# TensorE starts a group of eight edge tiles when both of its quads are ready

## What was changed

For the first tile of a window TensorE waits for both quads of the window; for the fifth tile it waits for nothing more. `quad_summed` still rises once after each quad.

```diff
                     for j in range(WINDOW):
                         q, s = 2 * w + j // QUAD, (w * WINDOW + j) % UNROLL
                         if j % QUAD == 0:
-                            if name in SCALED:
-                                pe.wait_ge(quad_scaled, n0 - quads_before(SCALED[0]) + q + 1)
-                            else:
-                                pe.wait_ge(quad_members, n0 + q + 1)
-                                pe.wait_ge(quad_landed[name][q % QRING], quad_there(name, q))
+                            if name in SCALED and j == 0:
+                                pe.wait_ge(quad_scaled, n0 - quads_before(SCALED[0]) + q + 2)
+                            elif j == 0:
+
+                                for at in (q, q + 1):
+                                    pe.wait_ge(quad_members, n0 + at + 1)
+                                    pe.wait_ge(quad_landed[name][at % QRING], quad_there(name, at))
                         into = half[:, 0:width] if j == 0 else half[:, bass.ds(slots[j - 1], width)]
                         ins = mm(into, onehot[:, s, :], rows[:, s, 0:width], start=False, stop=True, skip_group_check=True)
                         if j % QUAD == QUAD - 1:
                             ins.then_inc(quad_summed, 1)
```

## What the kernel has to compute

```python
# L0, three times: mean over neighbours, then two dense products
msg_sum = jax.ops.segment_sum(h[src], dst, num_segments=N_NODES)
# L1: attention; weights per edge and head
out = jax.ops.segment_sum(xt[row] * alpha[..., None], col, num_segments=n)
# L2: four Runge-Kutta stages, edges taken both ways (a pass forward, a pass backward)
def f(y):
    return jax.ops.segment_sum(y[src3] * e3, dst3, num_segments=N)
# L3: one row of h_all per (source, edge type), scaled by an edge weight
agg = jax.ops.segment_sum(h_all[src, etypes] * norm, dst, num_segments=x.shape[0])
```

## The kernel as it stood

| | |
|---|---|
| median of 3 runs | 20395.77 us |
| profiled execution, its time | 20578.56 us |
| its span | 20576.7 us |
| granted TensorE clock, mean | 0.621 |
| PE busy | 9923.1 us, 48% |
| DVE busy | 6081.3 us, 30% |
| ACT busy | 2692.3 us, 13% |
| POOL (GpSimd) busy | 13390.4 us, 65% |
| L450, the gathers of the sum passes but the attention pass | 10560 gathers (6160 + 3520 + 880), 971 to 977 ns each |
| chain that ended last, largest entries | POOL rows L450 24%, PE ps L1085 6% |

### One profiled run, no edit

One profiled execution on the slowest core, in us unless ns is written; L12 is line 12 of the kernel. 1 busy time (PEld: TensorE's weight loads), 2 busy tenths in 40 slices (PEclk: granted clock), 3 DMA queues, 4 the chain that ended last, 5 costly groups with the idle time before them and its releaser, 6 DMA issues.

```text
span 20576.7 us, 135910 instructions
## 1 busy us (share of the span) xinstructions
PE 9923.1 (48%) x41175; PEld 7027.6 (34%) x41176; DVE 6081.3 (30%) x10030; ACT 2692.3 (13%) x4455; POOL 13390.4 (65%) x13147
## 2 busy tenths in 40 slices
PE   5305444444377755444444444344444444449644
PEld 2203333333333344333333333333333333334333
DVE  8401111111267655222222222222222222236322
ACT  0001011111055531110100101010110011000010
POOL 5876666766766686666666666666666666640465
PEclk8655555555588767555555555555555555559755
DMA  1111121211233323112121121211212112126312
GB/s 32 10 15 47 47 45 46 44 49 46 32 86 86 64 41 98 46 46 45 46 49 46 46 46 46 49 46 46 46 46 49 46 46 46 46 35 283 146 46 45
DMA packets 590981, 1145.42 MB, mean 56 GB/s; under 512 B 256087, under 2 KB 323295, under 8 KB 564694
## 3 DMA queue, kind: packets, MB, share of 16 engines
q0 software_dynamic: 420480, 761.05, 17.8%
q1 hardware_dynamic: 166339, 375.59, 5.1%
q10 hardware_dynamic: 3600, 1.51, 0.0%
HBM read 827.39 MB, written 308.00 MB: 55 GB/s over the span
## 4 chain that ended last, share of the span: by engine, by line
POOL 30%; another core or an unknown queue 23%; issue 20%; PE 13%; DVE 6%; DMA 4%; ACT 3%; ACTq 0%; DVEq 0%; POOLq 0%; SPq 0%
POOL rows L450 24%; PE ps L1085 6%; POOL list_f L434 5%; PE ps L1187 3%; ACT work L508 3%; DVE onehot L755 2%; DMA rows<-table,rows_F 2%; DVE rows L769 1%; DMA rows<-table,rows_R 1%; PE ps L1138 1%; POOL list_r L434 1%; PE ps L1091 1%; PE ps L1157 1%; DVE ADM L851 0%
## 5 line engine op out<-in xcount | busy, mean ns | idle before, releaser
L1085 PE MATMUL ps<-rows,onehot 128*128 128x128 f32 (+1 forms) x22880 | 5256.5, 402 | 7585.1 <-DVE rows L769 3951.1
L450 POOL DMA_INDIRECT rows<-table,rows_F x6160 | 6016.6, 977 | 3058.4 <-issue 1771.9
L1085 PEld LDWEIGHTS ps<-rows,onehot 128*128 128x128 f32 x22880 | 4625.3, 296 | 8673.4 <-issue 7380.2
L450 POOL DMA_INDIRECT rows<-table,rows_R x3520 | 3427.8, 974 | 1622.6 <-issue 1000.9
L508 ACT COPY work<-ps 128x1188 f32 x1430 | 1643.3, 1149 | 15744.6 <-remote 8643.5
L755 DVE TENSOR_TENSOR onehot<-iota,list_F 128x512 f32<-128x512 f32 x1980 | 1283.6, 690 | 5861.8 <-ACT work L508 3323.7
L1074 PE MATMUL ps<-naught 128*128 128x396 bf16 x4290 | 1563.6, 497 | 1536.1 <-issue 1535.2
L450 POOL DMA_INDIRECT rows<-rel_table,rows_F x880 | 854.1, 971 | 1262.1 <-DMA rel_table<-list_R 856.9
L434 POOL DMA_INDIRECT list_f<-list_F,work x850 | 1066.2, 1254 | 401.5 <-issue 258.6
L434 POOL DMA_INDIRECT list_r<-list_R,rows_R x850 | 1121.0, 1319 | 258.9 <-issue 258.9
L461 POOL DMA_INDIRECT rows<-gat_table,rows_F x880 | 904.0, 1027 | 496.2 <-DVE work L591 251.4
(11 more groups left out here) (202 smaller groups left out, 5620.8 us busy)
## 6 DMA issues: line engine op xcount, KB each, us to landing
rel_table<-list_R SPq DMA_DIRECT2D x196, 1024.0 KB, 3.9
rows<-table,rows_F POOLq DMA_INDIRECT x6160
gat_rows<-rows SPq DMA_DIRECT2D x220, 264.0 KB
rows<-gat_rows SPq DMA_DIRECT2D x220, 264.0 KB
rows<-table,rows_R POOLq DMA_INDIRECT x3520
rows<-gat_table,rows_F POOLq DMA_INDIRECT x880
rows<-rel_table,rows_F POOLq DMA_INDIRECT x880
list_f<-list_F,work POOLq DMA_INDIRECT x850
```

What stands on the lines that cost most here:

```text
L450: pool.indirect_dma_start(out=rows[:, t % UNROLL, 0:FEAT], out_offset=None, in_=from_table, in_offset=bass.IndirectOffsetOnAxis(ap=rows_of ...
L1085: ins = mm(into, onehot[:, s, :], rows[:, s, 0:width], start=False, stop=True, skip_group_check=True)
```

## Timing with the edit

The kernel became slower: 20607.43 us (median of 4 runs, 20601.31 to 20617.87) beside 20404.11 us (4 runs of before, 20375.64 to 20440.47), a ratio of 1.01 with a 95% interval of 1.0087 to 1.0113. That is 203 us more, 1.0%. The granted clock of TensorE over the whole span rose from 0.621 to 0.666.

A forecast was written before the change was run, and what follows sets the result against it. The prediction took GpSimd's gathers to bound the sum passes; some 480 delays at 1.5 us each added 700 us to the kernel before, giving 21,100 us, range 20,600 to 21,700.

The forecast's parts named there:

- The sum passes are bound by GpSimd, which issues the gathers.: In the sum passes, GpSimd's gathers set the pace: 0.95 us plus 0.30 us issue each, 5.0 us a quad.
- 16.4 ms: Time of all sum passes, over which delays at one per 34 us were counted, giving some 480.
- The undisturbed gather pass: Without delays, the first quad is summed about 11.5 us after its gathers, 3.5 us left, the second about 6.5; nothing stalls.
- lead of 15 us: In the sum passes, GpSimd waits for quad q summed only before gathering quad q+4; some 10 us were unused.
- Delays of the pipeline: In the sum passes, late copies hold up VectorE and GpSimd; some 480 at 1.5 us each would cost 700 us.
- three cases: Late ScalarE copies in the stretch read, with the change costing some 6 us, about 0 and 2 us.
- GpSimd's remote stalls: 234 in 8000 us, one per 34 us; this rate was taken for the frequency of pipeline delays.
- The other side that the prediction named: GpSimd's own stalls refill the lead, absorbing all; fewer TensorE waits, near 20,350 us; chances 0.05 faster, 0.15 same.

## Review

### Why the prediction was right in its direction and wrong in its cause and size

The main cause of the measured loss of 203 us lies in the attention pass. In it, the one sum pass of thirteen whose rows are loaded by SyncE's queue and not gathered by GpSimd, a window is paced by a closed loop (ScalarE's copy of the window before, VectorE's one-hots, VectorE's scaling of the second quad, TensorE's matmuls, next copy). The change put the first quad's matmuls inside this loop. The pass's 110 windows took 6.85 us each instead of 5.10 us, 190 us together. With the joint wait in this pass alone the kernel was 179 us slower (ratio 1.0082); with it in the other twelve passes alone the ratio was 0.9999.

Step by step:

- "The sum passes are bound by GpSimd, which issues the gathers." This is the step that failed. It holds for twelve of the thirteen. In the attention pass GpSimd gathers nothing for the sums and TensorE is on the chain that sets the pace, which a stretch of the timeline or of the chain of waits inside that pass would have shown: 556.4 us for 110 windows are 5.10 us per window of two quads, where a window of eight gathers takes 10. The sum counted this pass as one more gather pass: its 16.4 ms match thirteen times 1.26 ms, while the twelve gather passes took 15.1 ms and this one 0.56 ms. All stretches that the prediction rested on were of the passes of the third layer.
- The undisturbed gather pass was right in kind: the first quad is summed later but within GpSimd's lead of 15 us (GpSimd needs a quad's place again only after gathering three more). Forecast 11.5 us after its last gather, measured 9.5 us: its signal rises behind its own four tiles, and the forecast had added the 2.07 us of the second quad's.
- Delays of the pipeline are common, and with the change each was to use up the rest of the lead: some 480 delays at 1.5 us, 700 us in all. Measured: nothing, 0.9999 (0.9989 to 1.0009) with the joint wait in those passes alone. GpSimd's waits for summed quads between 10000 and 18000 us (those put down to TensorE and the "remote" ones, whose end the profile ascribes to nothing) were 956 us before and 900 us after. The price of a delay was taken from three cases, the dearest of them at the start of a pass, where the ring is just being filled.
- What the delays are had been misread too. They were taken for late copies that hold back VectorE and then TensorE, and GpSimd's remote stalls for something apart. The trace shows that TensorE's own signals come late: of GpSimd's 299 stalls of over 1 us in that stretch of the kernel before, all but 3 were at the wait for a summed quad alone, and 291 of them ended within 0.5 us of a signal's update on record. After the change a window's last matmul ended at 12328.43 us, and the two instructions that wait for TensorE's signals, ScalarE's for the window and GpSimd's for its first quad, both began 4.3 us later:

```profile
12328.02 0.41 PE L1093 MATMUL ps<-work,ident 128*128 x2
...
12332.68 1.15 ACT L508 COPY work<-ps 128x1188 f32 x1 [10.22 <-remote]
12332.71 0.95 POOL L450 DMA_INDIRECT rows<-table,rows_R  x1 [3.70 <-remote]
```

  The trace's record of the semaphores has both quads' signals at 12332.45 and 12332.54 and the window's at 12332.58. In the kernel before it is the same: the matmuls of two quads ended at 12405.95 and 12412.12, the signals came at 12421.24 and 12421.33. When the signals of two quads arrive together, it makes no difference to GpSimd that the first had been summed 6 us earlier. It was common before the change: in 272 of the 587 windows of the gather passes that have both signals clearly on record, the first quad's came only after the second quad's last matmul. That this is why the twelve passes lost nothing is argued from the trace; no run took the late signals away.
- The other side that the prediction named, that the delays are absorbed, is what happened in the gather passes; the end near 20,350 us that it gave for it missed the attention pass just as well.
- The size: 203 us, not some 700 us. That 20607 us lies at the lower edge of 20,600 to 21,700 us is owed to a cost that the forecast did not contain.

The 1.75 us per window divide as follows, as means over the windows of the pass. The copy (1.15 us), the one-hots (1.3 us) and the scaling behind them (0.7 us) stayed as they were. From the end of the scaling to the end of the quads' last matmul it was 1.60 us before and 3.21 us after, and from there to the next copy 0.37 and 0.52 us. This growth has two parts, which no run separates: the first quad's work moved into the loop, and a lower clock (granted 0.71 instead of 0.89). The clock's part can be estimated: sixteen records took 2.96 us (median) in the changed pass and 1.96 us at a granted clock of 0.99, in the variant described next, so the low clock accounts for up to 1.0 us of these 2.96 us.

Turning VectorE's order in the attention pass, so that it scales both quads before it makes the next one-hots, takes the copy out of what holds TensorE: with the joint wait still in place the pass took 364 us, and the kernel 0.38% less time than before the change. That order without the joint wait was not run.

### What to carry to other kernels

A helper that is called thirteen times can be bound by different things in its calls: read one window of each kind of pass before a total is multiplied by thirteen. When a wait is joined or moved later, ask for each pass which work it had been hiding; where a closed loop through other engines sets the period, the moved work is paid there, and here it came with a lower clock of TensorE on top (0.71 instead of 0.89). Where GpSimd set the pace, waiting 5 us longer for the first quad cost nothing measurable (0.9999), although GpSimd did run out of its lead at times; the price of a delay should be read from many stalls and not from the dearest.

### What the runs showed of the hardware that was not expected

- TensorE's completion signals came late by microseconds in the passes in which GpSimd gathers. For the 1102 windows whose signal the trace records, the lag behind the last matmul's recorded end averaged 4.5 us in the twelve gather passes of the kernel before, with 209 of over 10 us and the longest 15.8 us; with the change it averaged 3.7 us, with 54 of over 10 us (1208 windows). In the attention pass, where GpSimd does not gather and for most of the time scatters, it was 0.01 us in every window on record. What holds them back was not tested. GpSimd's stalls end with such signals: 234 remote stalls in 8000 us of the kernel before, 4.9 us at most.
- A higher clock of TensorE bought nothing where it was not on the chain. With the joint wait in the twelve gather passes alone, its granted clock in 10000 to 12000 us was 0.64 instead of 0.57, TensorE's busy time there 823 us instead of 889 us, and the kernel's time the same (0.9999). Why the clock rose there and fell in the attention pass is open.
